# Triangle product on 8 cores: one transfer for the two channels of a pair, ring of five pair slots

**Trace summary.** How to read it: one execution, slowest core, us unless ns; L and a number is a source line. 1 busy time by engine, 2 the same in 40 slices (tenths; PEclk the granted TensorE clock), 3 DMA queues, 4 the chain that set the end, 5 groups by cost and what they waited for, 6 DMA issues and landing times. The chain is left out here.

```text
span 1088.2 us, 19553 instructions; the slowest of 8 cores (1067.1 to 1088.2 us)
## 1 busy us (share of the span) xinstructions
PE 991.5 (91%) x5506; PEld 789.0 (73%) x5506; DVE 758.4 (70%) x2082; ACT 787.3 (72%) x1699; POOL 725.8 (67%) x773
## 2 busy tenths in 40 slices
PE   7999999999999999999999977778777769999993
PEld 6999998888888888888888864444444438888882
DVE  7766666999999999999999832222222246788887
ACT  3677777999999999999999972222222225788886
POOL 4766663898899888998889961322222235688885
PEclk9788888999999999999999998999999989999997
DMA  9667676999999999999999869999999955155422
GB/s 254 186 183 171 182 177 177 254 290 293 281 284 280 319 267 288 285 287 301 281 281 291 256 224 279 338 320 339 326 336 330 328 175 188 60 170 157 156 100 116
DMA packets 75226, 266.89 MB, mean 245 GB/s; under 512 B 7025, under 2 KB 25970, under 8 KB 66034
## 3 DMA queue, kind: packets, MB, share of 16 engines
q1 hardware_dynamic: 75122, 265.65, 80.3%
HBM read 171.25 MB, written 94.37 MB: 244 GB/s over the span
## 5 line engine op out<-in xcount | busy, mean ns | idle before, releaser
L676 POOL TENSOR_TENSOR gated_b<-linear,gate 128x512 f32<-128x512 f32 x192 | 248.1, 1292 | 109.6 <-ACT linear L619 78.2
L472 DVE TENSOR_TENSOR zt_low<-ps_zt,zt_high 128x512 fp32r<-128x512 f32 x288 | 198.0, 688 | 55.1 <-ACT zt_high L607 55.1
L439 DVE BATCH_NORM_STATS2 stats<-incoming 128x6 f32<-128x256 f32 x576 | 224.8, 426 | 5.5 <-DMA incoming<-z_all 5.5
L659 POOL TENSOR_TENSOR zn<-incoming,rstd 128x384 f32<-128x384 f32 x252 | 205.1, 829 | 0.0
L910 PE MATMUL ps_x<-incoming,a_then_x 128*48 128x384 f32 x768 | 145.5, 513 | 61.3 <-DMA incoming<-b_scratch 61.0
L613 ACT ACTIVATE gate<-ps_gate,bgb_col 128x512 f32<-128x512 f32 x267 | 185.3, 694 | 8.9 <-PE ps_gate L734 5.1
L607 ACT ACTIVATE zt_high<-ps_zt 128x512 fp32r<-128x512 f32 x288 | 174.4, 606 | 4.8 <-PE ps_zt L726 0.4
L886 POOL TENSOR_TENSOR square_sum<-square_sum,x_square 128x384 f32<-128x384 f32 x64 | 64.6, 1009 | 167.7 <-ACT x_square L872 167.6
L726 PE MATMUL ps_zt<-identity,zn 128*128 128x128 f32 x1152 | 175.7, 276 | 0.4 <-POOL zn L670 0.4
L726 PEld LDWEIGHTS ps_zt<-identity,zn 128*128 128x128 f32 x1152 | 146.6, 143 | 37.0 <-POOL zn L670 0.6
L867 ACT ACTIVATE x_out<-ps_x 128x384 f32<-128x384 f32 x64 | 31.4, 491 | 175.6 <-PE ps_x L910 175.6
(11 more groups left out here) (169 smaller groups left out, 2020.5 us busy)
## 6 DMA issues: line engine op xcount, KB each, us to landing
incoming<-z_all SPq DMA_DIRECT2D x144, 512.0 KB, 10.7
b_scratch<-gated_b SPq DMA_DIRECT2D x71, 1024.0 KB, 7.8
incoming<-b_scratch SPq DMA_DIRECT2D x122, 576.0 KB, 14.4
gate_scratch<-own_gates SPq DMA_DIRECT2D x36, 256.0 KB, 3.9
fgate<-gate_scratch SPq DMA_DIRECT2D x12, 768.0 KB, 7.4
fz<-z_rows SPq DMA_DIRECT2D x12, 768.0 KB, 9.0
out<-result SPq DMA_DIRECT2D x11, 768.0 KB, 3.8
incoming<-b_scratch SPq DMA_DIRECT2D x6, 504.0 KB, 9.1
```

What stands on the lines that cost most here:

```text
L439: dve.bn_stats(stats[s % STATS_RING][:, ((g % STATS_G) * GT + t) // 2, :], z_tiles(g)[:, t:t + 2].rearrange("p t c -> p c t")).then_inc(me ...
L472: dve.tensor_tensor(zt_low[g % zt_ring][:], ps_zt[g % turned_ring][:], zt_high[g % zt_ring][:].bitcast(F32), ALU.subtract).then_inc(low_do ...
L659: pool.tensor_tensor(zn[g % zn_ring][:, NORM_ACT:GT], z_tiles(g)[:, NORM_ACT:GT], scale, ALU.mult)\
L676: pool.tensor_tensor(to, linear[of_pool(g) % linear_slots][:], gate[g % gate_slots][:], ALU.mult)\
```

**Old kernel.**

| what | value |
|---|---|
| time, median of 3 runs | 1068.99 us |
| span of the profiled execution (its own timed run is not recorded), core 2, the slowest | 1088.2 us; 1067.1 us on core 7 |
| granted TensorE clock in it, core 2 and core 7 | 0.951 and 0.983 |
| PE, ACT, DVE, POOL busy share of the span | 91%, 72%, 70%, 67% |
| first and last matmul of the triangle product | 655.8 and 881.8 us |
| loads of a channel in it | 122 of 576 KB, 14.4 us from issue to landing (median) |

**Reference program.**

```python
def layer0(z):
    z_n = layernorm(z)
    a = linear(z_n, Wa, ba) * sigmoid(linear(z_n, Wga, bga))
    b = linear(z_n, Wb, bb) * sigmoid(linear(z_n, Wgb, bgb))
    x = einsum('bijd,bjkd->bikd', a, b)
    x = layernorm(x)
    return z + linear(x, Wo, bo) * sigmoid(linear(z_n, Wgo, bgo))

def layer1(pair):
    left = linear(pair, W_left, b_left) + linear(pair, W_eq, b_eq)
    right_sum = sum(linear(pair, W_right, b_right), axis=2, keepdims=True)
    out = (left * right_sum * sigmoid(linear(pair, W_gate, b_gate))) @ W_out + b_out
    return layernorm(out + pair)
```

**Modification.** A load now takes both channels of a pair, 1,152 KB, from a view of `b_scratch` in which the pair is the first axis. In a slot, the two channels of a partition stand behind each other. The ring has five such slots in the same memory. Three pairs are loaded early where six channels were. There is one semaphore per pair slot, and TensorE waits for one load per pair.

```diff
--- before.py
+++ after.py
@@ -53,8 +53,8 @@
 
 PAIR = 2
 
-B_EARLY = 6
-B_RING = LOAD_RING * LOAD_G * GT * D // (LB * L)
+B_EARLY = 3
+B_RING = LOAD_RING * LOAD_G * GT * D // (PAIR * LB * L)
 
 EARLY_P = 112
 
@@ -372,11 +372,11 @@
                 for k in range(BATCH_RING):
                     sp.wait_ge(stored[k], 16 * len(range(k, batches_before, BATCH_RING)))
 
-            def load_b_early(d):
-                last_load = loads - LOAD_RING + ((d + 1) * LB * L - 1) // (LOAD_G * GT * D)
+            def load_b_early(m):
+                last_load = loads - LOAD_RING + ((m + 1) * PAIR * LB * L - 1) // (LOAD_G * GT * D)
                 wait_normed(sp, LOAD_G * (last_load + 1))
-                sp.dma_start(b_slot(incoming, d)[0:EARLY_P], b_channels(b_dram)[d, 0:EARLY_P])\
-                    .then_inc(b_loaded[d], 16)
+                sp.dma_start(b_slot(incoming, m)[0:EARLY_P], b_pairs(b_dram)[m, 0:EARLY_P])\
+                    .then_inc(b_loaded[m], 16)
 
             sp.dma_start(raw["columns"][:], given["columns"]).then_inc(columns_loaded, 16)
             sp.dma_start(raw["rows"][0:1, 0:n_own], given["rows"][:, 0:n_own]).then_inc(own_rows_loaded, 16)
@@ -401,9 +401,8 @@
                 else:
                     store_last()
 
-                for d in range(2 * (n - early_loads), 2 * (n - early_loads + 1)):
-                    if 0 <= d < B_EARLY:
-                        load_b_early(d)
+                if 0 <= n - early_loads < B_EARLY:
+                    load_b_early(n - early_loads)
             wait_stored(batches - 1)
             sp.wait_ge(last_stored, 16 * BATCH_G)
             for k in range(OWN_SLOTS):
@@ -785,19 +784,19 @@
                     multiply(g)
 
 
-def b_channels(b_dram):
-
-    return b_dram.rearrange("d (p c) -> d p c", p=P)
-
-
-def b_slot(incoming, d):
-
-    k = d % B_RING
-    return incoming[:, k * LB * L:(k + 1) * LB * L]
+def b_pairs(b_dram):
+
+    return b_dram.rearrange("(m e) (p c) -> m p e c", e=PAIR, p=P)
+
+
+def b_slot(incoming, m):
+
+    k = m % B_RING
+    return incoming[:, k * PAIR * LB * L:(k + 1) * PAIR * LB * L].rearrange("p (e c) -> p e c", e=PAIR)
 
 
 def triangle(nc, a_then_x, incoming, b_loaded, b_dram, x_sum, square_sum, identity):
-    b_view = b_channels(b_dram)
+    b_view = b_pairs(b_dram)
     x_ring, turned_ring, out_ring, pairs = 6, 2, 3, D // PAIR
     R = ROWS_OWN
 
@@ -830,15 +829,15 @@
 
         @block.sync
         def _(sp):
-            def load_b(d):
-
-                wait(sp, x_multiplied, d - B_RING + 1)
-                sp.dma_start(b_raw[d % B_RING], b_view[d]).then_inc(b_loaded[d % B_RING], 16)
-
-            for d in range(B_EARLY):
-                sp.dma_start(b_raw[d][EARLY_P:], b_view[d, EARLY_P:]).then_inc(b_loaded[d], 16)
-            for d in range(B_EARLY, D):
-                load_b(d)
+            def load_b(m):
+
+                wait(sp, x_multiplied, PAIR * (m - B_RING + 1))
+                sp.dma_start(b_raw[m % B_RING], b_view[m]).then_inc(b_loaded[m % B_RING], 16)
+
+            for m in range(B_EARLY):
+                sp.dma_start(b_raw[m][EARLY_P:], b_view[m, EARLY_P:]).then_inc(b_loaded[m], 16)
+            for m in range(B_EARLY, pairs):
+                load_b(m)
 
         @block.vector
         def _(dve):
@@ -894,21 +893,20 @@
 
         @block.tensor
         def _(pe):
-            def wait_loaded(d):
-
-                loads = d // B_RING + (2 if d % B_RING < B_EARLY else 1)
-                pe.wait_ge(b_loaded[d % B_RING], loads * 16)
+            def wait_loaded(m):
+
+                loads = m // B_RING + (2 if m % B_RING < B_EARLY else 1)
+                pe.wait_ge(b_loaded[m % B_RING], loads * 16)
 
             def multiply(m):
 
                 wait(pe, x_copied, m + 1 - x_ring)
-                for e in range(PAIR):
-                    wait_loaded(PAIR * m + e)
+                wait_loaded(m)
                 for n in range(LB):
                     for e in range(PAIR):
                         d = PAIR * m + e
                         last = pe.matmul(ps_x[m % x_ring][e * HALF_P:e * HALF_P + R, 0:L], a_then_x[:, n, :, d],
-                                         b_raw[d % B_RING][:, n * L:(n + 1) * L], start=n == 0, stop=n == LB - 1)
+                                         b_raw[m % B_RING][:, e, n * L:(n + 1) * L], start=n == 0, stop=n == LB - 1)
                         if n == LB - 1:
                             last.then_inc(x_multiplied, 1)
```

**Forecast.** The prediction took DMA transfers to bound the triangle product. From 1069.0 us it subtracted only 1.9 us for 64 fewer completions, with start, end and `finish` unchanged, giving 1067.1 us, range 1061.5 to 1070.5 us.

**Outcome.** The edit hardly moved the run time (-0.27%).

The changed kernel takes 1066.47 us (median of 8 runs) where the kernel before takes 1069.28 us in the same rounds. The ratio is 0.9973, with a 95% interval of 0.9962 to 0.9984: 2.9 us less. In 11 later runs it was 0.9978 (0.9968 to 0.9987), or 2.4 us less. In some executions of either kernel the cores of a die show a lower clock and take longer, and the ratios leave these out.

The account below looks back on a forecast made before the run.

Parts of the forecast that it names:

- The stage is bound by its transfers: In the triangle product, the 16 DMA engines are fully busy at 331 to 336 GB/s and set the pace, not PE.
- Waiting for a pair and freeing a pair slot as a whole cost almost nothing: In the triangle product, one larger load per pair and whole-slot freeing cost almost nothing; four pairs of lookahead cover the queue.
- 64 completions fewer, 1.9 us at 30 ns each: In the product's loads, 64 of 128 completions go, each a small packet per engine, saving 1.9 us; upper bound 12.8 us.
- The start and end of the stage keep their order: At both ends of the triangle product, the order was taken as unchanged, so no time was added or removed there.
- A slower rate from reading two channels alternately, 1073 us: In the product's loads, alternating channels 594 KB apart might cost 2% of the rate, about 1073 us; chance of slower 0.13.

**Why the prediction named the right size and missed the main cause.**

- **The stage is bound by its transfers: right.** From 700 to 800 us, in the middle of the product, the DMA share is 1.00 to 1.01, at 330 to 338 GB/s, in the kernel before, in the changed one, and with four transfers per pair. In the changed kernel TensorE's mean granted clock in that stretch was 0.81 of full speed on six cores, between its two levels of 1.2 and 2.4 GHz, and 1.00 on two, and from first to last matmul the product took 219.2 to 220.7 us on the six and 219.9 to 220.2 us on the two.
- **Waiting for a pair and freeing a pair slot as a whole cost almost nothing: right, as far as the runs can tell.** With pair slots but one transfer for each channel, the kernel was still 1.6 us faster than before (ratio 0.9985, 0.9976 to 0.9995), and the middle of the stage was no slower: 13,000 packets in 179.7 us, against 179.0 and 179.8 us in the changed kernel.
- **64 completions fewer, 1.9 us at 30 ns each: mis-sized.** It is 67 fewer (1,120 small packets instead of 2,192, 16 to a transfer): 61 in the main loop, three of the early loads and three of the small loads at the start. A completion's 4-byte packet occupies an engine for 9 ns in the trace. Cutting the loads of the main loop into four parts each, 183 more transfers, cost 2.6 us (1.5 to each side), or 14 ns each; that makes 0.9 us for the 61 of the main loop, 0.4 to 1.4. Putting those 61 back cost 0.7 us, which is within the noise of zero, and the middle of the stage takes the same time in the profiles of both kernels, within 0.8 us. So this term is between nothing and some 1 us. The Trainium skill, "DMA: Bandwidth & Descriptors", section "Anatomy of one DMA — SWDGE (gpsimd) path", calls the semaphore write itself essentially free; that section is about transfers issued by GpSimd, and the 9 ns of those issued by SyncE here agree.
- **"The start and end of the stage keep their order", and so cost nothing: the step that failed.** The order is kept, the time is not, and this is the main cause of the gain: from the last matmul of `project` to the 2,000th packet of the stage it took 28.8 us before and 26.5 and 26.6 us after (means of 8 cores), 2.2 to 2.3 us of the 2.4 and 2.9 us measured. Two things came together in it.
- **The first part, shown by runs: fewer small loads.** When the stage opens, nothing is queued. Its first transfers load the last 16 partitions of the early channels, six of 72 KB before, and SyncE needs about 0.42 us to issue each, so the first full load comes about 1.3 us later than behind three. With these six merged into three in the kernel before, and nothing else changed, it took 1067.55 us, 1.4 us less (ratio 0.9987, 0.9979 to 0.9996), and the stretch to the 2,000th packet was 1.3 us shorter. With twelve instead of three in the changed kernel it took 1071.68 us, 4.4 us above it, 0.49 us for each added one. Putting six back in the changed kernel made that stretch 0.8 to 0.9 us longer, but the time only 0.4 us, which is within the noise of nothing and of 1.4 us alike. So this part is about 1 us, 0.8 to 1.4.
- **The second part, read from traces alone: the stage opens earlier.** From the last matmul of `project` to the first load of the next stage it took 6.0 us or a little more in kernels with six early loads, issued while `project` still stores, and 4.9 us in those with three (means of 8 cores; 6.0 to 6.2 in three profiles against 4.85 to 5.0 in six). In the former the last stores land late. The DMA view of the kernel before, core 5, 628.5 to 632.5 us:

```profile
DMA packets 501, 0.91 MB, mean 226 GB/s; under 512 B 62, under 2 KB 62, under 8 KB 500
...
q14 instruction: 1, 0.01, 2.7%
```

  and the same core from 632.5 to 635 us:

```profile
GB/s 0 33 0 33 33 33 33 0 33 33 33 0 33 33 0 0 0 33 33 0 33 33 33 33 0 0 0 0 0 0 0 0 0 0 0 0 0 0 0 0
DMA packets 18, 0.03 MB, mean 13 GB/s; under 512 B 2, under 2 KB 2, under 8 KB 18
```

  One read of 8 KB of instructions took 1.7 us (2.7% of 16 engines x 4 us) amid the last stores; after it, 16 packets of 2 KB come one at a time, as from a single engine that is behind the 15 others, and the next stage's loads wait for them. In the changed kernel the read came later, when the stores were through (the same core, 632.5 to 635 us):

```profile
q1 hardware_dynamic: 48, 0.17, 26.0%
q14 instruction: 1, 0.01, 0.9%
```

  The cores bear this out. In all 24 core traces with six early loads (the kernel before twice, and with its small loads merged) such a read falls 2.7 to 4.7 us ahead of the first load. It takes 0.4 to 2.2 us, and the longer it takes, the later the stage opens, almost one to one: 5.1 to 5.2 us after the last matmul where the read took 0.4 us, 6.8 us where it took 2.2 us (correlation 0.995). In the 48 with three early loads it falls behind the first load, and the time is 4.8 to 5.0 us, but for one core with 5.9 us, where another read, of 16 KB, met the stores. Why the read moved, no run isolates; since it moved in every kernel with three early loads, and not when only the small loads were merged, it goes with the early loads or the pair slots, and not with the number of later transfers. What the earlier opening is worth in time is not isolated either: the stretch to the 2,000th packet was another 0.9 to 1.0 us shorter in the changed kernel (26.5 and 26.6 us) than in the kernel before with its small loads merged (27.5 us).
- **A slower rate from reading two channels alternately, 1073 us: did not come.** From 700 to 800 us the rate is 334 to 335 GB/s before (second profile) and 333 to 338 GB/s after.

The sum: 0.8 to 1.4 us from the small loads, about 1 us from the earlier opening of the stage, and up to 1 us from the completions, against 2.4 and 2.9 us measured. The forecast of 1.9 us less came near by luck: its one term was too large by about 1 us or more, and another of some 2 us was missing.

**What to carry to other kernels.**

Merging transfers pays where the queue is empty, not where it is full: at the head of a stage a small transfer cost 0.47 and 0.49 us in two runs, about the time of its issue (a third run had 0.13 us, within its noise of either), and in a full queue some 14 ns. So count the issues between a barrier and the first large transfer, and merge or move those first. When a transfer is cut, cut it so that each part still spans all 128 partitions.

**What the runs showed of the hardware that was not expected.**

- Transfers over 64 neighbouring partitions cost a third of the rate: 222 GB/s where the kernel before has 335, and the kernel took 1175.86 us, 105 us more than before. With every second partition instead, 64 in each transfer as well, the rate is nearly untouched, 330 to 333 GB/s. The Trainium skill, "SBUF — State Buffer", section "Can I just issue two DMAs to hit both halves?", says that two transfers to the two halves do not add up; the queued ones here agree.
- A single read of 8 KB of instructions that meets stores took 0.4 to 2.2 us, and the stage behind the stores opened later by nearly the same time.
- Small loads to the last 16 partitions do not get faster by merging: with three of two channels each a packet took 0.40 to 0.52 us in the median, with six of one channel 0.24 to 0.27 us, and the last of them ended 4.5 to 4.6 us after the first issue, against 4.4 to 4.6 us. What merging gave was the earlier full load.
- The mean granted clock of TensorE fell from 1.00 to 0.81, between its two levels, on six of eight cores of the changed kernel, at 644 to 645 us, when TensorE had been busy without a gap since about the first matmul of the product (core 5), and stayed there to some 806 us, with matmuls of 567 ns in the median instead of 486 ns. It cost nothing: the product took as long as on the two cores at full clock, and PE waited less for DMA, 31.7 to 35.2 us against 53.3 and 55.5 us.
